# Recurrence of a layer kernel: three dependent VectorE passes cut into pieces of 512 tokens and crossed between the two halves of a chunk, and both betas of a chunk ahead of the sigmoids on ScalarE

**Trace summary.** One profiled execution on the slowest core, in us unless ns is written; L12 is line 12 of the kernel. 1 busy time (PEld: TensorE's weight loads), 2 busy tenths in 40 slices (PEclk: granted clock), 3 DMA queues, 4 the chain that ended last, 5 costly groups with the idle time before them and its releaser, 6 DMA issues.

```text
span 951.7 us, 11026 instructions; the slowest of 8 cores (936.9 to 951.7 us)
## 1 busy us (share of the span) xinstructions
PE 709.7 (75%) x3266; PEld 323.8 (34%) x3266; DVE 810.7 (85%) x656; ACT 639.4 (67%) x559; POOL 265.3 (28%) x263
## 2 busy tenths in 40 slices
PE   0000468677887760999999999999999893579998
PEld 0000123233333220385444444444443341234443
DVE  5899998889989898999999999999999996483442
ACT  6986987797787975587787877777777752431111
POOL 3752011222112120013443434444444430111210
PEclk9999989789988885999999999999999997799999
DMA  9994467332133078695576768686868889989993
GB/s 203 184 252 135 125 116 150 34 34 21 13 34 33 1 229 168 182 264 135 163 194 166 207 164 210 166 188 163 198 173 248 208 225 220 275 194 285 313 287 109
DMA packets 215738, 158.63 MB, mean 167 GB/s; under 512 B 179824, under 2 KB 180592, under 8 KB 215680
## 3 DMA queue, kind: packets, MB, share of 16 engines
q1 hardware_dynamic: 178736, 110.39, 48.8%
q0 software_dynamic: 34640, 36.80, 17.2%
q10 hardware_dynamic: 2304, 10.75, 3.5%
HBM read 92.37 MB, written 36.70 MB: 136 GB/s over the span
## 4 chain that ended last, share of the span: by engine, by line
DVE 44%; issue 19%; ACT 14%; PE 11%; DMA 8%; SPq 3%; DVEq 1%; ACTq 0%; POOLq 0%
DVE QO L1203 12%; DVE AM L1181 11%; PE P L1240 10%; DVE RA L1193 5%; DMA xt<-x 3%; DVE At L691 2%; DVE kmax L360 2%; ACT BE L629 2%; ACT BE L627 2%; ACT BE L631 2%; DVE Bt L671 2%; ACT RG L619 2%; DMA hqT_d<-HT 2%; DMA XB<-wd 1%; DVE SA L1187 1%
## 5 line engine op out<-in xcount | busy, mean ns | idle before, releaser
L1067 PE MATMUL P<-wT,xqT 128*128 128x512 bf16 (+1 forms) x1536 | 306.5, 361 | 11.2 <-ACT sE L1113 6.6
L1067 PEld LDWEIGHTS P<-wT,xqT 128*128 128x128 bf16 x1536 | 149.4, 98 | 168.1 <-issue 16.8
L569 PE MATMUL P<-mix_k,wk 128*128 128x512 bf16 x256 | 73.1, 456 | 152.0 <-DVE mix_k L477 109.2
L1240 PE MATMUL P<-wdT,hqT 128*128 128x512 bf16 x704 | 159.4, 390 | 33.0 <-DMA hqT<-hqT_d 18.3
L1089 ACT ACTIVATE XB<-XB,big 128x2048 f32<-128x2048 uint16 (+2 forms) x56 | 110.5, 1973 | 80.8 <-DVE XB L1195 55.7
L1181 DVE TENSOR_REDUCE AM<-XB 128x128 f32<-128x2048 f32 (+2 forms) x56 | 125.5, 2242 | 10.9 <-DMA XB<-wd 10.9
L1203 DVE SCALAR_TENSOR_TENSOR QO<-QU,SA 128x2048 bf16<-128x2048 bf16 (+2 forms) x56 | 125.9, 2247 | 9.1 <-ACT QU L1094 9.1
L1195 DVE SCALAR_TENSOR_TENSOR XB<-XB,RA 128x2048 f32<-128x2048 f32 (+2 forms) x56 | 126.2, 2254 | 5.8
L1094 ACT ACTIVATE QU<-XB,nbig 128x2048 uint16<-128x2048 f32 (+2 forms) x56 | 110.4, 1972 | 8.2
L1006 POOL TENSOR_TENSOR XB<-GS,sE 128x768 f32<-128x768 f32 x44 | 79.9, 1815 | 120.1 <-DVE QO L1203 120.1
L1240 PEld LDWEIGHTS P<-wdT,hqT 128*128 128x128 bf16 x704 | 70.0, 100 | 122.4 <-issue 44.5
(11 more groups left out here) (121 smaller groups left out, 903.8 us busy)
## 6 DMA issues: line engine op xcount, KB each, us to landing
XB<-wg SPq DMA_DIRECT2D x22, 512.0 KB, 4.0
XB<-wu SPq DMA_DIRECT2D x22, 512.0 KB, 4.2
hqT_d<-HT POOLq DMA_DIRECT2D x44, 256.0 KB, 2.9
xt<-x SPq DMA_DIRECT2D x16, 512.0 KB, 9.5
s_d<-sR POOLq DMA_DIRECT2D x16, 512.0 KB, 6.1
XB<-wd SPq DMA_DIRECT2D x16, 512.0 KB, 4.6
xL<-x SPq DMA_DIRECT2D x32, 256.0 KB, 8.5
sL<-s_d POOLq DMA_DIRECT2D x32, 256.0 KB, 7.4
```

The source lines that it names most:

```text
L569: last = pe.matmul(ps[:, p_off + 512 * q:p_off + 512 * (q + 1)], wch[w][c % 2][:, 128 * j:128 * (j + 1)], mix[w][:, S * j + t_off + 512 * ...
L1067: last = pe.matmul(ps[:, 1024 * g + w * a:1024 * g + w * (a + 1)], xqT[:, D * (ti + a) + 128 * j:D * (ti + a) + 128 * (j + 1)], wT[n % 3][ ...
L1240: last = pe.matmul(bank(k), hqT[i][:, 128 * n:128 * (n + 1)], wdT[:, D * n + HF * q:D * n + HF * (q + 1)], start=(n == 0), stop=(n == NNC ...
```

**Timings so far.**

- measured time, median of 3: 955.59 us (953.88 to 1032.66)
- profiled execution, slowest core: 952.78 us, span 951.7 us
- spans of the 8 cores in it: 936.9 to 951.7 us, mean granted clock 0.939 to 0.945
- VectorE busy in the span: 810.7 us (85%)
- ScalarE busy: 639.4 us (67%)
- TensorE busy: 709.7 us (75%)
- stretch 134 to 374 us (240 us, the recurrence): VectorE 216.33, ScalarE 190.40, TensorE 169.81 us busy, granted clock 0.85
- VectorE idle in the recurrence before the product of beta and v (L683), released by ScalarE (L631): 6.3 us in 8 waits

**Reference program.**

```python
xn = layernorm(x)                                # x: (8, 2048, 1024) f32
shifted = pad(xn[:, :-1, :], one row of zeros)   # the token before
xr, xk, xv = (xn * m + shifted * (1 - m) for m in (time_mix_r, time_mix_k, time_mix_v))
r, k, v = xr @ W_r.T, xk @ W_k.T, xv @ W_v.T     # 1024 channels (16 heads of 64)
w = -exp(time_decay); u = time_first
def step(a, bst, kt, vt):                        # once per token, all channels apart
    wk = kt + u;  p = maximum(bst, wk)
    e1, e2 = exp(bst - p), exp(wk - p)
    out = (e1 * a + e2 * vt) / (e1 + e2 + 1e-8)
    ww = bst + w; p2 = maximum(ww, kt)
    e1b, e2b = exp(ww - p2), exp(kt - p2)
    return e1b * a + e2b * vt, p2 + log(e1b + e2b + 1e-8), out
rwkv = sigmoid(r) * outs
normed = (rwkv - mean) * rsqrt(var + 1e-5) * gamma + beta    # per head, over tokens and channels
s = normed @ W_o.T
h = silu(fp4(xn) @ fp4(w_gate).T) * (fp4(xn) @ fp4(w_up).T)  # fp4: blocks of 16, width 2816
out = x + s * silu(fp4(h) @ fp4(w_down).T)
```

**Patch.** The passes of VectorE that make the differences, multiply them by the share and add `At` are each issued as two instructions of 512 tokens, and each piece waits for the same piece of the pass before. The work of a chunk is put in another order: beta times v of the second half comes before the gating of the first half, and the maximum of the next chunk's k comes one pass later, after the share pass. On ScalarE the three steps that make beta are a function of their own, called for both halves before the sigmoids; and `exps` finishes one half before the other. The counts that others wait for are doubled where a pass is now two instructions.

```diff
--- before.py
+++ after.py
@@ -583,7 +583,7 @@
             pe.wait_ge(mix_ready, 2 * NCh)
             for h in range(2):
                 if c >= 1:
-                    pe.wait_ge(d_ready, 2 * (c - 1) + h + 1)
+                    pe.wait_ge(d_ready, 2 * (2 * (c - 1) + h + 1))
                 product("v", c, P1, HS * h, HS * h, 2).then_inc(v_done, 1)
             pe.wait_ge(w_in["r"][b], 16 * (c // 2 + 1))
             pe.wait_ge(mix_ready, 3 * NCh)
@@ -601,11 +601,9 @@
                     act.wait_ge(alpha_ready, n - 1)
                 act.activation(Yt[h][:, :], P0[:, HS * h:HS * (h + 1)], AF.Relu,
                                bias=kbia[:, c:c + 1]).then_inc(y_ready, 1)
-            for h in range(2):
-                n = 2 * c + h
                 act.wait_ge(y_ready, n + 1)
                 if c >= 1:
-                    act.wait_ge(ds_ready, n - 1)
+                    act.wait_ge(ds_ready, 2 * (n - 1))
                 act.activation(EK[h][:, :], Yt[h][:, :], AF.Exp, bias=nkcl[:, 0:1]).then_inc(ek_ready, 1)
                 act.wait_ge(ek_ready, n + 1)
                 act.activation(Yt[h][:, :], Yt[h][:, :], AF.Exp, bias=kcl[:, 0:1],
@@ -618,17 +616,21 @@
                     act.wait_ge(rw_ready, 2 * (c - 1) + h + 1)
                 act.activation(RG[h][:, :], P0[:, HS * h:HS * (h + 1)], AF.Sigmoid).then_inc(sig_ready, 1)
 
-        def shares(n):
-            c, h = n // 2, n % 2
+        def betas(n):
+            h = n % 2
             act.wait_ge(alpha0, n + 1)
             if n >= 2:
                 act.wait_ge(a_scanned, n - 1)
-                act.wait_ge(ds_ready, n - 1)
             act.activation(BE[h][:, :], Yt[h][:, :], AF.Relu, bias=neg1[:, 0:1]).then_inc(be_step, 1)
             act.wait_ge(be_step, 2 * n + 1)
             act.activation(BE[h][:, :], BE[h][:, :], AF.Ln, bias=ones1[:, 0:1]).then_inc(be_step, 1)
             act.wait_ge(be_step, 2 * n + 2)
             act.activation(BE[h][:, :], BE[h][:, :], AF.Exp, scale=-1.0).then_inc(beta_ready, 1)
+
+        def shares(n):
+            c, h = n // 2, n % 2
+            if n >= 2:
+                act.wait_ge(ds_ready, 2 * (n - 1))
             act.activation(SS[h][:, :], Yt[h][:, :], AF.Ln, bias=eps1[:, 0:1],
                            scale=cexp[:, c:c + 1]).then_inc(ss_step, 1)
             act.wait_ge(ss_step, n + 1)
@@ -643,7 +645,9 @@
         act.wait_ge(decay_done, 2)
         exps(0)
         for c in range(NCh):
+            betas(2 * c)
             shares(2 * c)
+            betas(2 * c + 1)
             sigmoids(c)
             shares(2 * c + 1)
             if c >= 1:
@@ -675,12 +679,15 @@
             vec.scalar_tensor_tensor(Yt[h][:, :], Bt[:, lo:hi], ewt[:, c:c + 1], Yt[h][:, :], OP.mult,
                                      OP.mult).then_inc(alpha0, 1)
 
-        def numerators(n):
+        def shared_v(n):
+            h = n % 2
+            vec.wait_ge(v_done, n + 1)
+            vec.wait_ge(beta_ready, n + 1)
+            vec.tensor_mul(BE[h][:, :], BE[h][:, :], P1[:, HS * h:HS * (h + 1)]).then_inc(bv_ready, 1)
+
+        def a_scan(n):
             h = n % 2
             lo, hi = HS * h, HS * (h + 1)
-            vec.wait_ge(v_done, n + 1)
-            vec.wait_ge(beta_ready, n + 1)
-            vec.tensor_mul(BE[h][:, :], BE[h][:, :], P1[:, lo:hi]).then_inc(bv_ready, 1)
             vec.wait_ge(bv_ready, n + 1)
             vec.wait_ge(alpha_ready, n + 1)
             if h == 0:
@@ -690,37 +697,60 @@
                 init = At[:, lo:lo + 1]
             vec.tensor_tensor_scan(At[:, lo + 1:hi + 1], AL[h][:, :], BE[h][:, :], init, OP.mult,
                                    OP.add).then_inc(a_scanned, 1)
+
+        QS = HS // 2
+
+        def differences(n):
+            lo = HS * (n % 2)
             vec.wait_ge(a_scanned, n + 1)
             if n >= 1:
                 vec.wait_ge(rw_ready, n)
-            vec.tensor_sub(DD[:, :], P1[:, lo:hi], At[:, lo:hi]).then_inc(d_ready, 1)
-
-        def outputs(n):
+            for a in range(2):
+                vec.tensor_sub(DD[:, QS * a:QS * (a + 1)], P1[:, lo + QS * a:lo + QS * (a + 1)],
+                               At[:, lo + QS * a:lo + QS * (a + 1)]).then_inc(d_ready, 1)
+
+        def shared(n):
             h = n % 2
-            lo, hi = HS * h, HS * (h + 1)
-            vec.wait_ge(d_ready, n + 1)
             vec.wait_ge(share_ready, n + 1)
-            vec.tensor_mul(DD[:, :], DD[:, :], SS[h][:, :]).then_inc(ds_ready, 1)
-            vec.wait_ge(ds_ready, n + 1)
-            vec.tensor_add(DD[:, :], DD[:, :], At[:, lo:hi]).then_inc(o_ready, 1)
-            vec.wait_ge(o_ready, n + 1)
+            for a in range(2):
+                vec.wait_ge(d_ready, 2 * n + a + 1)
+                vec.tensor_mul(DD[:, QS * a:QS * (a + 1)], DD[:, QS * a:QS * (a + 1)],
+                               SS[h][:, QS * a:QS * (a + 1)]).then_inc(ds_ready, 1)
+
+        def summed(n):
+            lo = HS * (n % 2)
+            for a in range(2):
+                vec.wait_ge(ds_ready, 2 * n + a + 1)
+                vec.tensor_add(DD[:, QS * a:QS * (a + 1)], DD[:, QS * a:QS * (a + 1)],
+                               At[:, lo + QS * a:lo + QS * (a + 1)]).then_inc(o_ready, 1)
+
+        def gated(n):
+            h = n % 2
+            vec.wait_ge(o_ready, 2 * (n + 1))
             vec.wait_ge(sig_ready, n + 1)
             vec.scalar_tensor_tensor(nrm[:, HS * n:HS * (n + 1)], DD[:, :], 1.0, RG[h][:, :], OP.mult, OP.mult,
                                      accum_out=rsum[:, n:n + 1]).then_inc(rw_ready, 1)
 
         decays(0)
-        for n in range(NH):
-            c, h = n // 2, n % 2
-            if h == 0:
-                decays(n + 1)
-                numerators(n)
-            else:
-                numerators(n)
-                if c + 1 < NCh:
-                    maxima(c + 1)
-            outputs(n)
-            if h == 1 and c + 1 < NCh:
-                decays(n + 1)
+        for c in range(NCh):
+            n = 2 * c
+            decays(n + 1)
+            shared_v(n)
+            a_scan(n)
+            differences(n)
+            shared(n)
+            summed(n)
+            shared_v(n + 1)
+            gated(n)
+            a_scan(n + 1)
+            differences(n + 1)
+            shared(n + 1)
+            if c + 1 < NCh:
+                maxima(c + 1)
+            summed(n + 1)
+            gated(n + 1)
+            if c + 1 < NCh:
+                decays(n + 2)
 
     def sp_S():
         for b in range(2):
```

**Forecast.** The prediction took the loop through three engines, 30.4 us a chunk, to bound the recurrence, with VectorE waiting for the k product. Terms +5, +1 and -3 gave +3 us: 958 us, between 949 and 964.

**After the run.** Run time went up by 0.52%.

The changed kernel takes 958.25 us (median of 20 runs), the one before 953.44 us (median of 20 runs taken with them). The ratio is 1.0052, with a 95% interval of 1.0029 to 1.0075: slower by 4 to 5 us, clear of noise and well within 2%. The profiled execution has spans of 943.5 to 951.9 us on the 8 cores, with granted clocks of 0.940 to 0.944.

What follows compares the result with a forecast made beforehand.

Steps and rivals of the forecast that it cites:

- VectorE's own gain: In the recurrence, smaller gaps save 0.7 us per chunk and the beta 0.8 to 1.0, from 29.6 to about 28 us.
- the small gaps: On VectorE, about 0.2 us idle before each pass that reads the one just ahead; the change takes this away.
- the extra piece: On VectorE, each extra piece of a split pass was priced at about 0.07 us.
- The loop through three engines: In the recurrence, maximum to next maximum: 5.2 + 3.96 + 8.30 + 3.45 + 9.4, plus 0.1 hand-over, 30.4 us.
- The first leg: From maximum to next chunk's first scan: shortened by one VectorE pass from 6.45 to about 5.2 us.
- The k product: On TensorE, about 9.4 us as a mean, after idleness and at a low granted clock; the next maximum needs it whole.
- The rival in which the product has the full clock and takes 7.1 us: Loop 28.1 us, VectorE sets the pace at 28, kernel about 944 us; no chance of its own given.
- The sum: Over the kernel: six turns +5 us, first chunk about +1, after the last maximum about -3; +3 us expected.
- Six turns: In the recurrence, six full turns, each 0.8 us longer, +5 us.
- the first chunk: In the recurrence, its k product also starts 3.6 us later, costing about +1 us.
- the end, behind the last maximum: There VectorE sets the pace again and gets its savings, about -3 us.

**Why the prediction was right, and which steps were off.**

The prediction was about 3 us slower, at 958 us; the kernel came out 4 to 5 us slower, at 958.25. That the two times agree so closely is partly chance: the forecast added 3 us to a first median of 955.59 us, and over 20 runs the kernel before has 953.44.

**The main cause** of the slower time is the k product of the next chunk. It overwrites the PSUM columns that the sigmoids read, so each half of it starts when the sigmoid of that half is done, and the maximum over k that VectorE takes needs it whole. The change puts the three steps of the second beta (3.5 us) ahead of the sigmoids, and so this product ends after VectorE gets to the maximum: VectorE waits 1.9 to 2.4 us for it in each of seven chunks, 16.2 us in all on the slowest core, where it had not waited before. With half of this product's matmuls left out and nothing else touched, the changed kernel fell from a turn of 30.68 us per chunk to 28.20 and took 943.22 us, 1% under the kernel before; the same halving in the kernel before left its turn at 29.57 us and brought its time no gain (ratio 1.002).

**VectorE's own gain was forecast right.** The prediction gave VectorE alone a turn of about 28 us, from gaps before dependent passes and the wait for the second beta. With the k product out of the way it was 28.20. Not all the small gaps went, as the prediction had it: in the changed kernel's recurrence the passes that read a scan just made still stood idle for 2.9 and 2.6 us in sum (3.3 and 2.6 before), while the gap before the share pass (1.6 us) is gone and that before the gating fell from 3.2 to 1.4. A pass in two pieces takes 1.20 us from start to start (154.66 to 155.86 us in the changed kernel) where a whole pass that the next one does not wait for takes 1.14 us (186.45 to 187.59 us in the kernel before), so the extra piece costs 0.06 us, and it hides the 0.17 us of idle time that a dependent whole pass showed. The Trainium skill, in "VectorE: DVE Perf Modes", section "The TRN2 errata", has the cost of small instructions as a fixed part of each one. These pieces agree in kind, with 0.06 us for the one that came on top.

**The loop through three engines was the right one.** It goes from one maximum over k through ScalarE's passes and sigmoids to the next k product and the next maximum. It was forecast at 30.4 us and measured 30.68, and that it came so close is partly chance too, as a leg 0.7 us too short and a product 0.5 us too long nearly cancel. In the turn from 159.06 us of the changed kernel's slowest core it is: 2.76 us from the maximum's start to ScalarE's first pass on k, 7.11 for its six passes on k (two clamps, four exponentials), 9.27 for beta, share and second beta, 2.46 for the table load, the first sigmoid and the hand-over, 8.87 for the k product and 0.12 to the next maximum, 30.59 in sum.

**The first leg was taken through the wrong engine.** The prediction went from the maximum to the first scan (5.2 us) and from there through VectorE to the first beta step (3.96 us), 9.16 in sum. The scan did start 5.35 us after the maximum. But once it starts sooner, VectorE is no longer the one that the beta steps wait for: ScalarE comes to them straight from its own six passes on k, with no idle time before, 2.76 + 7.11 = 9.87 us after the maximum. That leg was 0.7 us too short. ScalarE's side of it had also grown: with one half finished before the other, its six passes on k take 7.21 us from the first start to the last end (161.82 to 169.03), where they took 6.68 in the kernel before (160.65 to 167.33). The prediction gave this new order no price. As it also has the first scan's input ready sooner, what it is worth on the whole is not shown.

**The k product was taken 0.5 us too long.** It was set at 9.4 us, the mean of the six before, and took 8.86 to 8.98 us in the six turns on the slowest core of the changed kernel. That it would run at a low clock for part of its time was right: 0.79 granted, after 7.9 us of idleness, against 1.00 for v and r behind it. The Trainium skill, in "TensorE: Matmul & The Clock Gate", section "Part 1: The HAM clock gate", has the array at half clock by default until activity lifts it. The trace agrees, with the low mean after the idleness and 1.00 behind it. The rival in which the product has the full clock and takes 7.1 us did not come about.

**The sum.** Six turns were forecast at +5 us and cost 184.05 - 177.41 = 6.6; the first chunk +1 against 1.2; the end, behind the last maximum, -3 against 30.78 - 33.56 = -2.8. The total in the recurrence is +5.1 against +3. Of the miss of 2.1 us, 1.6 lie in the turns, 1.1 us each where 0.8 was put. That the time at the end of the recurrence reaches the end of the kernel was right: 5.1 us there, 4.8 in the medians.

**What the parts are worth.** With ScalarE's two betas moved ahead of the sigmoids and nothing changed on VectorE, the kernel took 959.16 us, ratio 1.0093: the maximum waits, and VectorE still has its old order. With the pieces and the crossed order on VectorE, but the second beta left behind the sigmoids, it took 961.17 us, ratio 1.0112: the crossed order asks for the second beta one pass sooner, while ScalarE makes it as late as ever, and VectorE waits 2.68 us for it in a turn. Together the second beta is there in time, and the share pass goes ahead of the maximum; what is left is that the k product ends last.

**What to carry to other kernels.**

When an engine is 90% busy in a loop (VectorE here, 216.33 of 240 us) and the rest is small gaps, closing the gaps helps only up to the next loop that goes through the other engines: add that one up from its hand-overs before the change, and see how much slack it has in every turn and not in one (here 0.8 to 1.9 us from the end of a k product to the maximum, while the change took 1.4 us off VectorE's turn and put 3.5 us into the other loop). What is put in front of the step that frees a shared buffer delays the next producer into it, here by the whole 3.5 us, even though ScalarE had idle time elsewhere in the turn. And when a leg of such a loop gets shorter, ask who arrives second at its end, as another engine may set it now.

**What the runs showed of the hardware.**

- Two ScalarE tables in turn cost little more than the load itself here: the last exponential ends at 178.18 us, the load runs from 178.20 for 1.28, and the sigmoid starts at 179.50. The Trainium skill, in "ScalarE: Activation LUTs", section "What ACT_TABLE_LOAD costs", has 1283 ns for the load, which agrees, and about 1380 ns of drain on top, for a switch of about 2.66 us; this trace has 1.32 us from the end of the pass before to the start of the one behind, and the measurement decides.
- The k product became steadier once VectorE waited for it. On the slowest core of the kernel before it took from 8.83 to 10.01 us from the second turn on, on that of the changed one 8.86 to 8.98 from the second turn on, with idle times before it of 5.65 to 7.63 us and of 7.89 to 8.16 us. On all 8 cores the last three took 8.86 to 9.02 us, against 8.36 to 9.98 in the kernel before. Why it varied less was not tried.
